# Order in which VectorE sums the three gated terms of the four token blocks

### Which function is being tuned?

```python
x = hidden_states                        # 64 batches x 64 tokens x 256
s0 = _dense(x, swi[0], swo[0])           # relu(x @ wi) @ wo, inner width 1024
s1 = _dense(x, swi[1], swo[1])
h = jax.nn.relu(jnp.einsum('bsd,bdf->bsf', x, wi_sel))
eo = jnp.einsum('bsf,bfd->bsd', h, wo_sel)
gate_in = jnp.concatenate([eo[:, 0], s0[:, 0], s1[:, 0]], axis=-1)
w = jax.nn.softmax(jax.nn.relu(gate_in @ g1) @ g2, axis=-1)
w = w[:, :, None, None]
return x + eo * w[:, 0] + s0 * w[:, 1] + s1 * w[:, 2]
```

### What was edited?

The sums are issued in two rounds: the early terms of blocks 0 and 1 and their `B` terms, then the same for blocks 2 and 3. Before, the early terms of all four blocks came first and the four `B` terms after them. The instructions, their number and shapes, and the stores are the same.

```diff
             dve.wait_ge(xt_loaded, 16)
             dve.wait_ge(e_loaded, 16)
-            for k in (0, 2):
-                ordered(add_term(k, 2, e_out[:, k:k + 2, :], 0, x_tok))
-                ordered(add_term(k, 2, s_out[:, k:k + 2, :], 1, acc))
-            for k in range(BLOCKS):
-                dve.wait_ge(block_done, k + 1)
-                add_term(k, 1, B_to[k].rearrange("p (k d) -> p k d", k=1), 2, acc).then_inc(out_done, 1)
+            for two in (0, 2):
+                ordered(add_term(two, 2, e_out[:, two:two + 2, :], 0, x_tok))
+                ordered(add_term(two, 2, s_out[:, two:two + 2, :], 1, acc))
+                for k in (two, two + 1):
+                    dve.wait_ge(block_done, k + 1)
+                    add_term(k, 1, B_to[k].rearrange("p (k d) -> p k d", k=1), 2, acc).then_inc(out_done, 1)
```

### Where does the old version spend its time?

The page is one execution under the profiler, slowest core; times in us unless marked ns, Lnnn a source line. Parts: engine busy times, 40 slices in busy tenths (PEclk is TensorE's granted clock), DMA queues, the critical chain, the costliest instruction groups (busy, mean ns, idle before and its releaser), DMA issues.

```text
span 89.3 us, 1289 instructions; the slowest of 8 cores (87.5 to 89.3 us)
## 1 busy us (share of the span) xinstructions
PE 83.0 (93%) x488; PEld 62.2 (70%) x488; DVE 42.4 (47%) x83; ACT 34.8 (39%) x59; POOL 20.8 (23%) x27
## 2 busy tenths in 40 slices
PE   5399999999999999999999999999999999999930
PEld 2052588888734989759988358865888899689920
DVE  0188696999300001781387306758163541109930
ACT  4404769563014403752393353965434221030000
POOL 1005777708682100007505200400400000000000
PEclk9999999999999999999999999999999999999997
DMA  2969999999999999999999999981027000000052
GB/s 17 267 175 315 324 316 366 345 316 341 319 352 338 334 338 352 349 367 327 338 345 327 367 367 380 282 301 40 4 59 231 0 0 0 0 0 7 0 187 48
DMA packets 5462, 20.40 MB, mean 229 GB/s; under 512 B 976, under 2 KB 2384, under 8 KB 3664
## 3 DMA queue, kind: packets, MB, share of 16 engines
q0 software_dynamic: 1920, 13.11, 42.4%
q1 hardware_dynamic: 3120, 6.89, 25.0%
q10 hardware_dynamic: 416, 0.32, 1.2%
HBM read 19.27 MB, written 1.05 MB: 228 GB/s over the span
## 4 chain that ended last, share of the span: by engine, by line
PE 91%; DMA 4%; DVE 1%; issue 0%; SPq 0%
PE hid L314 22%; PE hid L370 8%; PE job_bank L435 8%; PE hid L408 8%; PE hid L449 7%; PE out_bank L354 7%; PE job_bank L354 7%; PE job_bank L386 4%; PE out_bank L333 4%; PE job_bank L333 4%; DMA raw<-swi_in 4%; PE job_bank L388 2%; PE job_bank L335 2%; PE out_bank L335 2%; PE hid L420 2%; PE job_bank L500 1%
## 5 line engine op out<-in xcount | busy, mean ns | idle before, releaser
L314 PE MATMUL hid<-x_hi,home 128*128 128x512 f32 x56 | 19.2, 404 | 0.0
L683 DVE TENSOR_TENSOR home<-raw,home 128x1024 fp32r<-128x1024 f32 (+1 forms) x13 | 14.2, 1101 | 6.5 <-ACT home L574 6.4
L666 DVE SCALAR_TENSOR_TENSOR h_lo<-hid,h_hi 128x512 fp32r<-128x512 f32 x18 | 12.1, 688 | 9.7 <-ACT h_hi L544 7.9
L544 ACT ACTIVATE h_hi<-hid 128x512 fp32r<-128x512 f32 x18 | 10.6, 596 | 11.8 <-PE hid L314 8.9
L574 ACT ACTIVATE home<-raw 128x1024 fp32r<-128x1024 f32 (+1 forms) x13 | 12.1, 954 | 1.7 <-DMA raw<-swi_in 1.7
L314 PEld LDWEIGHTS hid<-x_hi,home 128*128 128x128 f32 x56 | 10.5, 188 | 2.7 <-issue 0.6
L314 PE MATMUL hid<-x_lo,home 128*128 128x512 f32 x28 | 11.0, 392 | 0.0
L261 POOL DMA_INDIRECT raw<-wi_in,row_of x6 | 6.7, 1120 | 9.6 <-DVE row_of L734 6.7
L261 POOL DMA_INDIRECT raw<-wo_in,row_of x6 | 5.8, 974 | 12.5 <-PE job_bank L435 11.1
L299 POOL DMA_INDIRECT e_rows<-unit_out,row_to x4 | 4.7, 1162 | 16.8 <-DVE unit_out L767 10.7
L370 PE MATMUL hid<-xs_raw,raw 128*128 128x128 f32 x64 | 7.7, 276 | 0.0
(11 more groups left out here) (100 smaller groups left out, 116.5 us busy)
## 6 DMA issues: line engine op xcount, KB each, us to landing
raw<-swo_in SPq DMA_DIRECT2D x2, 512.0 KB
raw<-swi_in SPq DMA_DIRECT2D x1, 1024.0 KB, 10.8
raw<-swo_in SPq DMA_DIRECT2D x1, 1024.0 KB, 6.9
raw<-swi_in SPq DMA_DIRECT2D x3, 256.0 KB, 6.2
g_sb<-g_in SPq DMA_DIRECT2D x1, 768.0 KB
x_raw<-x_in SPq DMA_DIRECT2D x2, 256.0 KB, 4.2
xs_raw<-xt_in SPq DMA_DIRECT2D x1, 512.0 KB, 9.0
e_out<-e_rows SPq DMA_DIRECT2D x1, 512.0 KB, 3.7
```

The costliest lines, as they stand in the source:

```text
L314: mm = pe.matmul(hid[q % HIDS][:, 0:n], w[:, o:o + P], x[:, c, x0:x0 + n], start=(c == 0 and i == 0), stop=(c == DC - 1 and i == 2))
L544: act.activation(to, frm, how).then_inc(hid_taken, 1)
L666: dve.scalar_tensor_tensor(out=to, in0=frm, scalar=0.0, in1=upper_part.bitcast(F32), op0=ALU.max, op1=ALU.subtract).then_inc(h_lo_done, 1)
L683: dve.tensor_tensor(lo[:, a:b], src[:, a:b], hi[:, a:b].bitcast(F32), ALU.subtract).then_inc(w_lo_done, 1)
```

### How fast was the old version?

| what | value |
| --- | --- |
| time, median of 3 runs | 91.67 us |
| the profiled execution's own time | 91.2 us |
| its span on the slowest core (core 7) | 89.3 us |
| spans of the eight cores | 87.5 to 89.3 us |
| granted TensorE clock, mean of each core | 0.993 to 1.000 |
| TensorE busy | 83.0 us (93%) |
| VectorE busy | 42.4 us (47%) |
| ScalarE busy | 34.8 us (39%) |
| GpSimd busy | 20.8 us (23%) |

### What was expected?

The prediction took TensorE, not VectorE, to set the pace at the kernel's end, with only the last store gaining: 91.67 - 0.2 = about 91.5 us, range 91.1 to 91.8 us.

### Did it help?

Run time went down by 0.56%.

The changed kernel took 90.92 us (median of 15 runs, 90.36 to 91.72) beside 91.52 us for the kernel before (15 runs, 91.27 to 102.19): a ratio of 0.9944, 95% interval 0.9921 to 0.9967. It is faster by 0.5 us, clear of the noise, and inside 2%. The forecast had the direction, but its range began at 91.1 us.

The account below looks back on a forecast made before the run.

Parts of the forecast that it names:

- TensorE sets the end and the last sum keeps its place: Kernel's end: 48 matmuls of blocks 2 and 3 run 5.86 us without a gap; the last sum can't start earlier.
- the order costs VectorE nothing: Sums on VectorE: block 2's starts near 84.8 us against 84.71 us, nothing added; some 0.25 us of slack stays.
- A slip from used-up slack, the way to the slower side: Last sum and store: they slip by 0.1 to 0.3 us if slack is used up, to about 91.9 us.
- the large store goes out 1.6 us earlier: ScalarE's 256 KB store of blocks 0 and 1: issued at about 83.25 us instead of 84.83 us.
- the last store gains from an emptier queue, having been held up by the large store before it: Block 3's store at the end: the only gain comes from an emptier queue of transfers, estimated 0.2 us.
- it can win at most 0.4 us: Last store's landing: gain bounded by 3.2 - 2.8 = 0.4 us if it is the slowest; half, 0.2 us, estimated.
- the landing is mostly a fixed delay, so that more isn't there: Store landings, 2.8 to 3.2 us after issue: mostly fixed delay, so no gain beyond the 0.4 us bound.

### Why the prediction named the store and missed the size

The main cause of the 0.5 us: the 256 KB store of the first two blocks leaves 1.6 us earlier, so it no longer forms one burst with the two last stores of 128 KB. From the start of the last sum to the end of the span the profiled cores took 3.09 us on average before and 2.66 us after. With the new order of the sums kept and the store put back to its old moment, the mean core span is that of the kernel before again (88.77 against 88.80 us). With the old order kept and a store of 256 KB sent out 5 us earlier in its place, the whole gain is there (88.18 us a core, ratio 0.9939). What such a burst costs goes by what the core beside it stores at the same time; that part is read from the traces, and no run changed it alone.

**That TensorE sets the end and the last sum keeps its place: right.** The last 48 matmuls took 5.86 us before and after on every core, and VectorE still waited 0.38 us for them, where the forecast left some 0.25 us.

**That the order costs VectorE nothing: right.** The sum of the third block starts 4.20 us after the gate, as before (4.21 us). A slip from used-up slack, the way to the slower side, appeared on no profiled core.

**That the large store goes out 1.6 us earlier: right.** It was issued at 82.97 us against 84.83 us, less 0.28 us by which the gate was earlier on that core.

**That the last store gains from an emptier queue, having been held up by the large store before it: right in part.** The gain does come in behind the last sum. But on cores 0, 1 and 5 of the kernel before, which have the same burst of three stores, the last one landed after 1.74 to 1.76 us, as fast as in the changed kernel (1.72 to 1.89 us). The core's own queue did not hold it up there. It was late on the cores whose neighbour had its burst at about the same time.

**That it can win at most 0.4 us: this is the step that failed.** The bound was the slowest of the three landings less the fastest, 3.2 - 2.8 us, on the supposition that the slowest was the last store's and the fastest unhindered, and half of it, 0.2 us, went into the sum. The trace of before has it the other way round: 3.2 us (3.15) is the first small store's, and 2.8 us (2.79) is the last store's own, and it was hindered like the others. In the changed kernel the same store on that core landed after 1.79 us. The right bound for that core was 2.8 - 1.8 = 1.0 us, and 1.0 us is what it won (3.74 to 2.72 us from last sum to end).

**That the landing is mostly a fixed delay, so that more isn't there: wrong with it.** The same store took 1.8 us or 2.8 us by what was in flight. Of the 1.0 us, 0.4 us lay before the end of the last packet and 0.6 us between the last packet and the landing. The Trainium skill, "DMA: Bandwidth & Descriptors", under "Latency and other measured facts", gives the latency of HBM as 0.2 us on average and 2 us at high load, and the fixed cost of a transfer as smaller with a lighter load. By that rule the part behind the last packet should shrink when fewer stores are in flight; the trace agrees, with 0.98 us before and 0.41 us after. That it is HBM's latency is not shown by these runs.

The size could have been read from the trace of before with one more look. Only core 7 was read, yet cores 0, 1 and 5 of that execution had 2.59 to 2.65 us from last sum to end, where core 7 had 3.74 us. The mean over the eight cores less the mean of these three, 3.09 - 2.61 = 0.48 us, comes near the gain, and it would have put the time near 91.2 us. Of the 0.3 us that remain to 90.92 us, 0.15 us is the start of the sum: the kernel before took 91.67 us in the three runs known then and 91.52 us in all fifteen. The rest lies in that single execution: over many, a core's span fell by 0.6 us (88.80 to 88.18 us with the store out of the way).

**Why some cores paid and others didn't** wasn't asked in the prediction. Cores of a pair (0 and 1, 2 and 3, and so on) that issued their large stores within 0.5 us of each other took 3.10 to 3.74 us from last sum to end, those more than 1.5 us apart 2.59 to 2.69 us. The Trainium skill, "HBM Reference", under "Specifications (TRN2)", says that the two cores of an HBM domain share its bandwidth; the pairing seen here fits it. That HBM is the shared part is not shown by these runs, which show only that it goes by pairs.

Open is a part of the time, not of the cause. For the kernel with the new order and the late store the ratio on record is 0.9955 (0.9921 to 0.9990), though its median is 91.38 us against 91.47 us. Taken by itself the ratio would allow the order a gain of 0.1 to 0.7 us. The mean core spans of the two leave it 0.03 us, or 0.1 us with the cores picked one by one, and on another chip the late store was 0.1 us the slower (88.99 against 88.88 us); the kernel with the old order has the whole gain without it.

### What carries over to other kernels?

An engine with slack still decides when transfers start: hand over first what is finished first, so that a large store is mostly through before the last, exposed ones are issued. When you bound what a transfer can win, take its unhindered time from a store that ran alone, or from a core that wasn't disturbed, never from the fastest of a group that was in flight together, and look up which of the group each time belongs to. Look at all cores, above all where the slowest of them is the metric. The distance needn't be large: with the store some 0.7 us later than in the changed kernel, half of the way back, 0.59 of 0.70 us a core were kept.

### What did the runs show of the hardware?

- Three stores in one burst (512 KB at some 340 GB/s) hardly delay the last one on a core whose neighbour is quiet: 2.59 to 2.69 us from last sum to end, as with the stores apart. Beside a neighbour's burst the end comes up to 1.1 us later.
- The delay can come without a lower rate. On core 7 of the kernel before the rate fell at the burst's end (149, 77 and 21 GB/s); on core 2 the packets ended 1.38 us after the last store's issue, as in the changed kernel (1.35 to 1.39 us), and the landing alone came late, 1.12 us after the last packet in place of 0.35 to 0.53 us.
- With the large store away early, the last store of 128 KB landed after 1.7 to 1.9 us in the changed kernel. In a burst beside a neighbour's, a store of 128 KB took up to 3.2 us.
